# Transposing attention probabilities in two row tiles of 64 rows, with two heads copied at once

## What was changed

Each 128x128 transpose of a probability block becomes two, one on partitions 0 to 63 and one on 64 to 127, each with 64 moving columns of the identity, and they write the two banks of one tensor `t_pair`. Two heads fill both banks. One instruction then copies both: ScalarE always takes heads 0 and 1, VectorE always heads 2 and 3. Heads 2 and 3 wait for the copy of 0 and 1, and the next step's head 0 for the copy of 2 and 3.

```diff
-        bank = [ctx.enter_context(nc.psum_tensor(f"bank{i}", [P, 512], F32)) for i in range(8)]
+        bank = [ctx.enter_context(nc.psum_tensor(f"bank{i}", [P, 512], F32)) for i in range(4)]
+        t_pair = ctx.enter_context(nc.psum_tensor("t_pair", [P, 2, 512], F32))
+        bank += [t_pair[:, half, :] for half in range(2)]
+        bank += [ctx.enter_context(nc.psum_tensor(f"bank{i}", [P, 512], F32)) for i in (6, 7)]
...
+        def pair_blocks():
+            return t_pair[:, :, :].rearrange("p h (c n) -> p h c n", n=HALF)
+        def probT_pair(j, s):
+            return probT[:, j:j + 2, :, s % 2 * P:(s % 2 + 1) * P].rearrange("p j m (h n) -> p h (j m) n", n=HALF)
...
             def prob_transpose(b, s, j):
                 pe.wait_ge(exp_done, 64 * b + J * s + j + 1)
                 for mt in range(NT):
-                    ins = nc.tensor.transpose(t_bank[j % 2][:, mt * P:(mt + 1) * P],
-                                              prob[:, s % 2, j, mt * P:(mt + 1) * P], ident[:, :])
+                    for half in range(2):
+                        r = slice(half * HALF, (half + 1) * HALF)
+                        c = (j % 2 * NT + mt) * HALF
+                        ins = nc.tensor.transpose(t_pair[:, half, c:c + HALF],
+                                                  prob[r, s % 2, j, mt * P:(mt + 1) * P], ident[r, r])
                 ins.then_inc(p_ps, 1)
...
-                    if not group_end:
-                        t_bank_freed(0, b, s)
+                    else:
+                        t_pair_freed(b, s)
                     prob_transpose(b, s, 0)
                     if late and s % 2 == 1:
                         next_scores((3,))
-                    t_bank_freed(1, b, s)
                     prob_transpose(b, s, 1)
...
-                    pe.wait_ge(pT_act, copies_act(b, s, 1))
+                    pe.wait_ge(pT_act, STEPS * b + s + 1)
                     prob_transpose(b, s, 2)
-                    pe.wait_ge(pT_act, copies_act(b, s, 2))
                     prob_transpose(b, s, 3)
...
-            def copy_probT(b, s, j):
-                act.wait_ge(p_ps, 64 * b + J * s + j + 1)
-                copy(probT[:, j, :, s % 2 * P:(s % 2 + 1) * P], by_block(t_bank[j % 2])).then_inc(pT_act, 1)
+            def copy_first_pair(b, s):
+                act.wait_ge(p_ps, 64 * b + J * s + 2)
+                copy(probT_pair(0, s), pair_blocks()).then_inc(pT_act, 1)
...
-                    if 2 in act_copies(b, s):
-                        copy_probT(b, s, 2)
-                    if 3 in act_copies(b, s):
-                        copy_probT(b, s, 3)
...
+            def copy_second_pair(b, s):
+                dve.wait_ge(p_ps, 64 * b + J * s + J)
+                nc.vector.tensor_copy(probT_pair(2, s), pair_blocks()).then_inc(pT_dve, 1)
```

More of the change, by code:

```diff
@@ L30 @@
 HEADS, HD = 16, 32
+HALF = P // 2
 G = HEADS // NT
@@ L56 @@
 OT_STEPS = {0: 3, 6: 0, 8: 1, 12: 2}
[L61 to L81, removed]
 def x1_tile(b, t):
@@ L289, in gnn_program @@
         dense_bank = (bank[3], bank[7])
-        t_bank, pv_bank = bank[4:6], bank[6]
+        pv_bank = bank[6]
+        def pair_blocks():
+            return t_pair[:, :, :].rearrange("p h (c n) -> p h c n", n=HALF)
+        def probT_pair(j, s):
+            return probT[:, j:j + 2, :, s % 2 * P:(s % 2 + 1) * P].rearrange("p j m (h n) -> p h (j m) n", n=HALF)
         def by_block(ps):
@@ L639, in weigh_v @@
                     need(pe, o_norm, G * b + g)
-                pe.wait_ge(pT_act, copies_act(b, s + 1))
-                pe.wait_ge(pT_dve, copies_dve(b, s + 1))
+                pe.wait_ge(pT_act, STEPS * b + s + 1)
+                pe.wait_ge(pT_dve, STEPS * b + s + 1)
                 for mt in range(NT):
@@ L652, in spread_recip @@
                 for t in range(NT):
-                    ins = nc.tensor.transpose(t_bank[0][:, t * P:(t + 1) * P],
+                    ins = nc.tensor.transpose(t_pair[:, 0, t * P:(t + 1) * P],
                                               recip_wide[:, J * t:J * t + J, :].rearrange("p a d -> p (a d)"),
@@ L660, in prob_transpose, with t_pair_freed @@
                 for mt in range(NT):
-                    ins = nc.tensor.transpose(t_bank[j % 2][:, mt * P:(mt + 1) * P],
-                                              prob[:, s % 2, j, mt * P:(mt + 1) * P], ident[:, :])
-                ins.then_inc(p_ps, 1)
[L665 to L674, removed]
+                    for half in range(2):
[3 more added lines that the diff above has]
+                                                  prob[r, s % 2, j, mt * P:(mt + 1) * P], ident[r, r])
+                ins.then_inc(p_ps, 1)
+            def t_pair_freed(b, s):
+                need(pe, pT_dve, STEPS * b + s)
             pe.wait_ge(w_lo, 4)
@@ L774, in _ @@
             iterations(batch)
-            pe.wait_ge(pT_dve, copies_dve(B, 0) - 1)
+            pe.wait_ge(pT_dve, STEPS * B)
             spread_recip(B - 1, G - 1)
@@ L896, in copy_recip @@
                 need(act, oT_lo, G * b + g)
-                copy(recip[:, :], t_bank[0][:, :]).then_inc(r_sb, 1)
+                copy(recip[:, :], t_pair[:, 0, :]).then_inc(r_sb, 1)
             def oT_high(b, g):
@@ L924, in batch @@
                         xT_high(b + 1, XT_EARLY[s], xT_bank[XT_EARLY[s]])
-                    copy_probT(b, s, 0)
-                    copy_probT(b, s, 1)
+                    copy_first_pair(b, s)
                     if s in OT_STEPS and not (first and s == 0):
@@ L1250, in batch @@
                     gb, gg = (b, s // NT - 1) if s > 0 else (b - 1, G - 1)
[L1251 to L1256, removed]
+                    if s > 0:
+                        copy_second_pair(b, s - 1)
+                    elif not first:
+                        copy_second_pair(b - 1, STEPS - 1)
                     if ahead:
@@ L1292, in _ @@
             iterations(batch)
-            copy_probT(B - 1, STEPS - 1, 2)
-            copy_probT(B - 1, STEPS - 1, 3)
+            copy_second_pair(B - 1, STEPS - 1)
             weigh(B - 1, G - 1)
```

## What the kernel has to compute

```python
def _L1_gnn_ref(x, spatial_encoding, edge_encoding, Wq, Wk, Wv, Wo):      # B=16, N=512, D=512, 16 heads of 32
    ...
    a = jnp.einsum('bhnd,bhmd->bhnm', q, k) * scale + bias                # bias = adj + adj
    ...
    p = jax.nn.softmax(a, axis=-1)
    ...
    o = jnp.einsum('bhnm,bhmd->bhnd', p, v)
    o = o.transpose(0, 2, 1, 3).reshape(B, N, D)
    return o @ Wo.T
x = _layernorm(x + _L0_gnn_ref(x, adj, ...), axis=-1)     # routed graph convolution, batch norm, relu
x = _layernorm(x + _L1_gnn_ref(x, adj, adj, ...), axis=-1)
```

## Baseline

| what | value |
|---|---|
| median of three runs | 2209.39 us (2207.82 to 2209.78) |
| span of the profiled execution | 2207.8 us |
| TensorE (PE) busy | 2118.2 us, 96%, 14627 matmuls |
| weight loads (PEld) | 1686.4 us, 76%, they overlap PE |
| VectorE (DVE) busy | 1585.9 us, 72% |
| ScalarE (ACT) busy | 1565.0 us, 71% |
| from 1000 to 1500 us: PE, DVE, ACT busy | 493.92, 367.01, 398.00 us |
| granted TensorE clock, mean of the span | 0.990 of full speed |
| chain that ended last: PE, "issue", ACT, DVE | 68%, 14%, 8%, 7% |

### Profiler output for the unedited kernel

The page is one execution under the profiler, slowest core; times in us unless marked ns, Lnnn a source line. Parts: engine busy times, 40 slices in busy tenths (PEclk is TensorE's granted clock), DMA queues, the critical chain, the costliest instruction groups (busy, mean ns, idle before and its releaser), DMA issues.

```text
span 2207.8 us, 42446 instructions
## 1 busy us (share of the span) xinstructions
PE 2118.2 (96%) x14627; PEld 1686.4 (76%) x14627; DVE 1585.9 (72%) x4020; ACT 1565.0 (71%) x3501; POOL 301.9 (14%) x659
## 2 busy tenths in 40 slices
PE   6999999689999999999999999999999999999996
PEld 5778887467777777777777777777777777777774
DVE  5887877366767676767676868686868686868675
ACT  3544443187878787878787878787878787878784
POOL 0000000110202020202020202020202020202011
PEclk9999999799999999999999999999999999999999
DMA  6444342687777777777777777777778777777761
GB/s 234 158 158 155 123 162 80 125 143 128 141 134 138 129 139 132 138 129 140 136 136 132 134 136 134 134 135 134 135 133 136 136 134 132 136 136 133 134 100 45
DMA packets 149008, 297.18 MB, mean 135 GB/s; under 512 B 14514, under 2 KB 14546, under 8 KB 148690
## 3 DMA queue, kind: packets, MB, share of 16 engines
q1 hardware_dynamic: 137490, 256.97, 62.1%
q0 software_dynamic: 11328, 37.76, 6.2%
HBM read 110.12 MB, written 50.33 MB: 73 GB/s over the span
## 4 chain that ended last, share of the span: by engine, by line
PE 68%; issue 14%; ACT 8%; DVE 7%; DMA 1%; POOL 0%; SPq 0%; DVEq 0%; ACTq 0%; POOLq 0%
PE bank L615 26%; PE bank L661 16%; PE bank L645 11%; PE bank L630 9%; ACT prob L886 4%; PE bank L535 2%; ACT probT L786 2%; DVE prob L1180 2%; PE bank L552 2%; DVE z L1145 1%; PE bank L653 1%; PE bank L587 1%; DVE st_ln L1138 1%; DMA qp<-stage_q 1%; ACT v L860 1%
## 5 line engine op out<-in xcount | busy, mean ns | idle before, releaser
L1180 DVE CUSTOM_DVE_ANT_0 prob<-bank,adj_sb 128x512 f32<-128x512 f32 x1024 | 657.8, 685 | 130.2 <-PE bank L630 128.4
L886 ACT ACTIVATE prob<-prob,neg_max 128x512 f32<-128x512 f32 x1024 | 731.6, 724 | 9.3 <-DVE neg_max L1189 5.4
L786 ACT ACTIVATE probT<-bank 128x512 f32<-128x512 f32 x824 | 455.3, 594 | 311.9 <-PE bank L661 309.5
L661 PE MATMUL bank<-ident,prob 128*128 128x128 f32 x4096 | 542.8, 275 | 9.8 <-ACT probT L786 9.7
L661 PEld LDWEIGHTS bank<-ident,prob 128*128 128x128 f32 x4096 | 465.5, 140 | 110.6 <-issue 45.3
L630 PE MATMUL bank<-kp,qp 128*128 128x512 f32 x1024 | 347.2, 420 | 9.0 <-DVE row_max L1180 8.0
L1194 DVE COPY probT<-bank 128x512 f32<-128x512 f32 x200 | 136.3, 685 | 231.7 <-PE bank L661 231.7
L645 PE MATMUL bank<-probT,v 128*32 128x256 f32 x4096 | 247.6, 382 | 7.6 <-DVE probT L1194 6.8
L630 PEld LDWEIGHTS bank<-kp,qp 128*128 128x128 f32 x1024 | 176.0, 190 | 41.3 <-DVE row_max L1180 18.7
L615 PE MATMUL bank<-xT,wkT 128*128 128x512 f32 x768 | 204.7, 403 | 1.5 <-DVE xT L959 1.5
L645 PEld LDWEIGHTS bank<-probT,v 128*32 128x32 f32 x4096 | 123.2, 109 | 108.0 <-issue 44.8
(11 more groups left out here) (112 smaller groups left out, 2088.1 us busy)
## 6 DMA issues: line engine op xcount, KB each, us to landing
kp<-stage_k SPq DMA_DIRECT2D x256, 256.0 KB, 6.7
qp<-stage_q SPq DMA_DIRECT2D x256, 256.0 KB, 8.4
x_raw<-in_x_dram SPq DMA_DIRECT2D x16, 1024.0 KB, 7.5
adj_raw<-in_adj_t_dram SPq DMA_DIRECT2D x16, 1024.0 KB, 9.6
outT_spill<-outT SPq DMA_DIRECT2D x16, 1024.0 KB, 5.1
v<-outT_spill SPq DMA_DIRECT2D x16, 1024.0 KB, 15.3
z<-in_x_dram POOLq DMA_DIRECT2D x64, 256.0 KB, 4.5
adj_sb<-in_adj_dram SPq DMA_DIRECT2D x64, 256.0 KB, 8.1
```

Of the source, the lines that this page charges most:

```text
L661: ins = nc.tensor.transpose(t_bank[j % 2][:, mt * P:(mt + 1) * P], prob[:, s % 2, j, mt * P:(mt + 1) * P], ident[:, :])
L786: return nc.scalar.activation(dst, src, ACT.Copy, scale=scale)
L886: nc.scalar.activation(prob[:, s % 2, j, :], prob[:, s % 2, j, :], ACT.Exp, scale=2.0, bias=neg_max[:, s % 2, j:j + 1], accum_out=row_sum[ ...
L1180: nc.vector.tensor_tensor_reduce(prob[:, s % 2, j, :], s_bank[j][:, :], adj_sb[:, t, :], 1.0, LOWEST, ALU.add, ALU.max, row_max[:, g % 2, ...
```

## Forecast, written ahead of the run

TensorE, busy 96% of the span, was taken to bound the kernel where the change acts; -113 us for shorter blocks, +170 for changes of tile shape and +10 for waits gave +67, near 2275 us, range 2110 to 2370 us.

## Measured

Slower: a run takes 1.2% more time than it did.

The changed kernel takes 2236.98 us (median of four runs, 2236.5 to 2238.28), against 2209.59 us before (median of four, 2207.82 to 2209.95): 1.24% slower, ratio 1.0124, 95% interval 1.0109 to 1.0138.

The account below looks back on a forecast made before the run.

Parts of the forecast that it names:

- TensorE bounds the kernel where the change acts, and the copies wait for it.: Whole span: TensorE busy 96%, ScalarE and VectorE idle before their copies, waiting for transposes, so TensorE's own stream decides.
- A half transpose takes 0.04 us, so shorter blocks bring 113 us.: Transposes on TensorE: a block of 16 halves takes 0.64 us, 0.22 less than today, times 512 blocks: -113 us.
- Every change of tile shape costs 0.19 us, 896 of them 170 us.: TensorE between full and row tiles: 1024 more changes less 128 beside the product with v, 0.19 us each: +170 us.
- Taken together, tiles cost 57 us (-113 + 170).: TensorE's transposes: shorter blocks at -113 us and changes of tile shape at +170 us, together a loss.
- The hand-over costs 10 us.: Copies of transposed pairs: VectorE's load rises to some 80% busy, heads 2 and 3 wait for both first heads: +10 us.
- The clock was left at its level.: Whole span: the sum held no term for a change in the granted clock.

## Afterwards

### Why the direction was right and the sum was not

The forecast was 2275 us, slower by 66; measured are 27 us (2236.98 against 2209.59). The main cause of the outcome is the hand-over of the transposed pairs, in which two heads fill both banks and one engine copies both, heads 0 and 1 by ScalarE, heads 2 and 3 (the second pair) by VectorE. Full transposes under the new hand-over took 2291.8 us, 3.70% or 82 us over the kernel before, and the row tiles took 54 us of it back. (The 82 and the 54 are differences between the same measured times, so that they give the 27 us together is no test of them; their sizes are what the runs show.)

- **TensorE bounds the kernel where the change acts, and the copies wait for it.** Right for the span, where it stayed busy for 94%, but not at the head of step 8, where TensorE now waits for a copy.
- **A half transpose takes 0.04 us, so shorter blocks bring 113 us.** The size was wrong. They start 0.032 us apart, (0.71 - 0.23) / 15, two of them in 0.064 us against 0.108 for a full one; a block takes 0.51 instead of 0.86 us, and 512 blocks save 0.35 x 512 = 179 us. The rate was taken from the product with v, whose matmuls start 0.050 us apart but move 256 columns each instead of 64; whether the columns or the tiles set those 0.050 us was not tested. The Trainium skill, TensorEngine Tiling (Array Packing), section Tiling Modes, Key Properties, says that different tiles can execute LdWeights and Matmul in parallel. The trace agrees: the two half transposes of a pair take 0.064 us together against 0.108 for a full one, 1.7 times the rate.
- **Every change of tile shape costs 0.19 us, 896 of them 170 us.** Right in kind, a little large. Between the same two scores of a plain step pass 3.19 us after and 3.27 before, while its two blocks are 0.70 us shorter; the 0.62 us missing are four changes of 0.155 us, 139 us for 896. (The 0.19 us also rested on 0.21 us for the matmul in front of the product with v; such matmuls start 0.23 us apart, which makes it 0.18.) The same section of the Trainium skill's page TensorEngine Tiling (Array Packing) says that changing the tiling mode drains TensorE. The trace agrees: each block's first weight load starts some 0.3 us after the matmul in front of it, where full tiles loaded theirs under that matmul.
- **Taken together, tiles cost 57 us (-113 + 170).** This is the step with the wrong sign. By the two terms as measured it is -179 + 139 = -40 us; the runs gave 39 us saved with the second pair's copy split between both engines and 54 us with VectorE's copy. That 40 meets 39 so closely is in part luck, since the lower granted clock of the row tiles at the ends took back some 10 us, which neither term holds.
- **The hand-over costs 10 us.** This is the step that failed most. The prediction gave no working for it but the mean load of VectorE (up to 78%, as forecast about 80%) and the wait for both first heads, and a mean says nothing of where in a step the copy stands. In step 8 (of the 16 steps of a batch) it stands behind 1.55 us of a sum and the statistics of the next layer norm, while TensorE has only 0.80 + 0.45 us of other work before it needs the banks: 1.40 us of stop in each batch. With the second pair of step 7 alone copied by ScalarE, the kernel took 2217.0 us, 20 less. With the second pair split between both engines by bank, it took 2214.8 us, 22 less. Measured as a whole, with full tiles, the term is 82 us, not 10.
- **The clock was left at its level.** The sum has no term for it, and the row tiles lost some at both ends: 0.83 from 445 to 475 us and 0.86 in the last 63 us before the last matmul, where the kernel before had 1.00. In the last batch TensorE had stood 1.12 us in each step, waiting for the copy of both first heads, before the clock fell. The loss is some 11 us by the estimate from the lengths of the groups. With full tiles under the new hand-over TensorE waited as long for these copies (6.7 us in the same steps, as with row tiles) and the clock kept 1.00 in the first batch and 0.94 at the end, so most of the loss goes with the row tiles; what in them does it was not tested.
- The Trainium skill's page TensorEngine Tiling (Array Packing), section PSUM Bottleneck, says that tiling speeds up TensorE but not the evacuation of PSUM, and advises to use both ScalarE and VectorE for it. The changed kernel already used both, one pair each; with the second pair shared by both as well, row tiles came to within 0.15% of the kernel before.

Two errors of opposite sign, 111 us too much for the tiles (+57 against -54 under this copy) and 72 us too little for the hand-over (10 against 82), left the forecast 111 - 72 = 39 us too high. That the kernel is slower was right by luck: the forecast put it down to the tiles, which saved time, and it came from the hand-over. Both ends add to it: the stretches with the first and the last batch, where fewer dense products stand between transposes and cover the waits, lost 5.9 and 9.8 us, against 0.9 us for a batch in between. Part of that is longer waits for the copies (1.12 us in a step of the last batch instead of 0.28), part the lower clock; this is read from the trace, and neither was tested alone. With the one copy of step 7 moved to ScalarE, the 14 batches in between took 9 us less than before the change, so what this kernel still loses, 7 us, it loses outside these batches.

### What to carry to other kernels

Cost a copy by its place in the queue of the engine that gets it, step by step, and not by that engine's mean load: find what stands in front of it, and what the waiting engine has left to do. When two buffers become one double-sized buffer, every reader and writer of either waits for both, so list each use of them (here the reciprocals, which had needed only one bank) before adding up. A faster tile shape is worth its shorter blocks less two changes of shape for each block; the shorter the block, the less of it is left. Compare the steady part and the ends of a pipeline each by itself, with the granted clock beside them.

### What the runs showed of the hardware

- Two row tiles of 64x128 that write two banks ran side by side: 16 loads and 16 matmuls of 64 columns in 0.71 us, 0.032 us apart, at a granted clock of 1.00.
- A change of shape between 128x128 and 64x128 cost about 0.155 us, close to the 0.18 to 0.19 us read from the change to 128x32 and back.
- At a granted clock of 0.5 (1.2 GHz) the 32 matmuls of a product with v lasted 3.64 us instead of 1.93, and a block of 16 half transposes 1.12 instead of 0.71. The stretches at that level came to 31, 34 and 24 us in the three kernels with row tiles, and to 3, 10 and 3 us in those with full ones, all of them in the first and the last batch.
- One copy of 1024 elements took 1.220 us on VectorE and 1.026 us on ScalarE, against 0.685 and 0.594 us for 512: one instruction of double size saves 0.15 and 0.16 us of duration against two.
